# A graph attention layer: one pipeline over units in place of two phases, the adjacency as a factor, and logits on 32-row tiles

**Profiler page.** How to read it: one execution, slowest core, us unless ns; L and a number is a source line. 1 busy time by engine, 2 the same in 40 slices (tenths; PEclk the granted TensorE clock), 3 DMA queues, 4 the chain that set the end, 5 groups by cost and what they waited for, 6 DMA issues and landing times.

```text
span 783.3 us, 20786 instructions
## 1 busy us (share of the span) xinstructions
PE 746.4 (95%) x7732; PEld 554.9 (71%) x7732; DVE 527.4 (67%) x1008; ACT 570.9 (73%) x860; POOL 296.6 (38%) x250
## 2 busy tenths in 40 slices
PE   5789999999999999999988999999999999999998
PEld 4557778777787777877776666667777666666775
DVE  4679998899988999889987544444444444444432
ACT  4678898888988889888896666555556666655553
POOL 1435445755557545575464221221222222121120
PEclk9799999999999999999999999999999999999999
DMA  8442343333333333433220000000000000000000
GB/s 238 106 107 76 104 108 96 99 87 94 107 99 98 85 96 105 103 95 86 65 72 2 1 28 27 27 27 27 27 26 15 19 21 27 27 27 27 27 28 28
DMA packets 61853, 50.12 MB, mean 64 GB/s; under 512 B 9984, under 2 KB 61568, under 8 KB 61824
## 3 DMA queue, kind: packets, MB, share of 16 engines
q1 hardware_dynamic: 60736, 48.67, 22.8%
q10 hardware_dynamic: 1088, 1.05, 0.4%
HBM read 16.13 MB, written 8.39 MB: 31 GB/s over the span
## 4 chain that ended last, share of the span: by engine, by line
PE 90%; DVE 3%; ACT 3%; issue 2%; DMA 1%; SPq 0%; DVEq 0%; ACTq 0%
PE front L624 16%; PE mixed L819 11%; PE back L819 11%; PE logit L624 11%; PE rough L624 10%; PE back L624 5%; PE mixed L624 5%; PE logit L703 4%; PE front L631 3%; PE rough L681 3%; PE logit L699 3%; PE logit L694 3%; PE back L734 2%; PE mixed L723 1%; PE front L644 1%
## 5 line engine op out<-in xcount | busy, mean ns | idle before, releaser
L1101 DVE TENSOR_TENSOR stack<-stack 128x512 f16<-128x512 f32 x128 | 88.2, 690 | 74.4 <-ACT stack L575 74.4
L366 POOL TENSOR_TENSOR scratch<-scratch 128x1024 f16<-128x1024 f32 x48 | 102.2, 2130 | 61.8 <-ACT scratch L482 61.1
L572 ACT ACTIVATE stack<-rough,bias_folded 128x512 f32<-128x512 f32 x64 | 43.7, 683 | 91.2 <-PE rough L624 91.2
L971 DVE TENSOR_TENSOR scratch<-scratch,weight 128x1024 f32<-128x1024 f32 x64 | 83.0, 1297 | 33.7 <-ACT scratch L493 29.8
L819 PE MATMUL mixed<-wf_hi,stack 128*128 128x256 f16 x512 | 87.2, 273 | 0.0
L819 PE MATMUL back<-wf_hi,stack 128*128 128x256 f16 x512 | 86.5, 273 | 0.0
L335 POOL TENSOR_TENSOR minus_mean<-mv,minus_one 128x4 f32<-128x4 f32 x32 | 6.3, 197 | 210.1 <-DVE mv L884 210.1
L482 ACT ACTIVATE scratch<-scratch 128x1024 f16<-128x1024 f32 x64 | 67.6, 1056 | 24.7 <-DVE scratch L971 24.7
L931 DVE TENSOR_TENSOR nT_lo<-front,nT_hi 128x512 f16<-128x512 f32 x64 | 41.1, 683 | 65.5 <-ACT nT_hi L423 65.5
L575 ACT ACTIVATE stack<-stack 128x512 f16<-128x512 f32 x128 | 80.6, 630 | 4.1
L493 ACT ACTIVATE scratch<-logit 128x1024 f32<-128x1024 f32 x64 | 65.5, 1024 | 21.9 <-PE logit L703 21.7
(11 more groups left out here) (135 smaller groups left out, 2101.0 us busy)
## 6 DMA issues: line engine op xcount, KB each, us to landing
stack<-qT SPq DMA_DIRECT2D x192, 64.0 KB, 2.0
stack<-kT SPq DMA_DIRECT2D x192, 64.0 KB, 2.1
hid<-in_x SPq DMA_DIRECT2D x16, 512.0 KB, 3.5
out<-hid SPq DMA_DIRECT2D x32, 256.0 KB, 2.2
adj_sb<-in_adj SPq DMA_DIRECT2D x16, 256.0 KB, 3.1
scratch<-in_L_gnn_Wf SPq DMA_DIRECT2D x2, 1024.0 KB, 8.4
scratch<-in_L_gnn_Wq ACTq DMA_DIRECT2D x1, 256.0 KB, 4.1
scratch<-in_L_gnn_Wk ACTq DMA_DIRECT2D x1, 256.0 KB, 6.1
```

Source lines behind the costliest of these rows:

```text
L366: pool.tensor_tensor(p_lo[j % 2], p32[j % 2], p_hi[j % 2], ALU.subtract).then_inc(p_lo_ready, 1)
L572: act.activation(h32[:, f % 4, :], hbank[f % 4], ACT.Gelu, bias=bias_folded[:, 4 + f:5 + f], scale=1.0 / WS).then_inc(gelu_done, 1)
L971: dve.tensor_tensor(p32[j % 2].rearrange("p (h q) -> p h q", q=P), e32[j % 2].rearrange("p (h q) -> p h q", q=P), graph(weight[par], j), A ...
L1101: dve.tensor_tensor(h_lo[:, f, :], h32[:, f % 4, :], h_hi[:, f, :], ALU.subtract)\
```

**Starting point.**

| What | Before |
|---|---|
| median of 3 runs (lowest to highest) | 785.0 us (784.3 to 786.18) |
| span of the profiled execution | 783.3 us |
| TensorE matmul busy (PE) | 746.4 us, 95% |
| VectorE busy (DVE) | 527.4 us, 67% |
| ScalarE busy (ACT) | 570.9 us, 73% |
| GpSimd busy (POOL) | 296.6 us, 38% |
| bytes moved by DMA | 50.12 MB, mean 64 GB/s |

**Computes.**

```python
normed = _layernorm(hidden, g1, b1)
q, k, v = (normed @ W + b, split into 8 heads, for W, b in (Wq, bq), (Wk, bk), (Wv, bv))
logits = jnp.einsum('bhnd,bhmd->bhnm', q, k) / math.sqrt(Hd)
logits = logits + (2.0 * adj - 1.0)
weights = jax.nn.softmax(logits, axis=-1)
weights = weights * (0.25 + 0.75 * adj)
weights = weights / jnp.maximum(weights.sum(axis=-1, keepdims=True), 1e-06)
attended = jnp.einsum('bhnm,bhmd->bhnd', weights, v)
hidden = hidden + attended @ Wo + bo
h2 = _layernorm(hidden, g2, b2)
ff = jax.nn.gelu(h2 @ Wf1 + bf1, approximate=False) @ Wf2 + bf2
return hidden + ff
```

**Modification.**

- Both phases become one loop over units. Iteration i holds the attention of unit i, the projections of unit i+1, the first feed-forward matmul of unit i-1 and the second of unit i-2. `core`, `nxt`, `ff1` and `ff2` switch these off at the ends.
- PSUM: `rough` and `logit` become one tensor `logit` of four banks, which holds two graphs at once; the rough logits are written where the logits will be. The feed-forward's results go through the two `front` banks, which the projections use too; before they had six banks.
- The logits have no stacking DMAs. A head has 32 rows, and each matmul reads its 32 partitions of `qT` and `kT` in place; four heads at four row offsets write into four banks. The rough logits are hi·hi alone; the logits are three matmuls per head.
- The adjacency is left out of the logits. exp(2·adj) is multiplied into the weight and into the guard; the guard is made by GpSimd from the exponential, not by ScalarE.
- GpSimd also makes every `p_lo` and the odd `h_lo`; VectorE makes `h_hi` and the even `h_lo`.

```diff
-            def rough_logits(u, j, par):
-                for h in range(H):
-                    c, r = divmod(h, HC)
-                    mm = pe.matmul(rough[:, h * P:(h + 1) * P], stack[0:3 * HD, par, 0, c, r, tok],
-                                   stack[0:3 * HD, par, 1, c, r, tok], start=True, stop=True)
+            def rough_logits(i, pr):
+                past(pe, exp_ready, i * U + 2 * pr)
+                pe.wait_ge(qk_hi, i * 4 + 4)
+                for j in range(2):
+                    tok = chunk(2 * pr + j)
+                    for c in range(DC):
+                        for r in range(HC):
+                            rows = slice(r * HD, (r + 1) * HD)
+                            mm = pe.matmul(logit_block(r, j, c), qT[rows, 0, c, tok], kT[rows, 0, c, tok],
+                                           start=True, stop=True)
                 mm.then_inc(rough_done, 1)
...
-            def logits(u, j, par):
-                for c in range(DC):
-                    pe.matmul(logit[:, c * HC * P:(c + 1) * HC * P].rearrange("p (r q) -> p r q", q=P),
-                              adj_hi[par][:, j, :], two_ident[:, :].unsqueeze(1).to_broadcast([P, HC, P]),
-                              start=True, stop=False)
-                    for r in range(HC):
-                        pe.matmul(logit[:, h * P:(h + 1) * P], stack[0:3 * HD, par, 1, c, r, tok],
-                                  stack[0:3 * HD, par, 0, c, r, tok], start=False, stop=False)
-                pe.wait_ge(shift_ready, b + 1)
-                for h in range(H):
-                    mm = pe.matmul(logit[:, h * P:(h + 1) * P], shift[:, h:h + 1].to_broadcast([P, P]),
-                                   ident_bf[:, :], start=False, stop=(h % HC == HC - 1))
+            def logits(i, pr):
+                pe.wait_ge(shift_ready, i * U + 2 * pr + 2)
+                for j in range(2):
                     for r in range(HC):
+                        for c in range(DC):
+                            s = r * DC + c
+                            pe.matmul(logit_block(r, j, c), shift[:, j, s:s + 1].to_broadcast([P, P]), ident_bf[:, :],
+                                      start=(j == 0 and c == 0), stop=False, skip_group_check=True)
+                for j in range(2):
+                    tok = chunk(2 * pr + j)
+                    for c in range(DC):
+                        for kp, qp in ((0, 0), (0, 1), (1, 0)):
+                            for r in range(HC):
+                                rows = slice(r * HD, (r + 1) * HD)
+                                mm = pe.matmul(logit_block(r, j, c), kT[rows, kp, c, tok], qT[rows, qp, c, tok],
+                                               start=False, stop=(j == 1 and c == DC - 1 and kp == 1),
+                                               skip_group_check=True)
...
+            def iteration(i, par, core=True, nxt=True, ahead=True, ff2=True, ff1=True):
+                    pe.wait_ge(gelu_done, i * FC - 2 * FC + 7)
+                    norm_transposes(0, i + 1, 0, front_bank(par, T0))
+                    pe.wait_ge(gelu_done, i * FC - 2 * FC + 8)
+                    norm_transposes(0, i + 1, 1, front_bank(par, T1))
+                    logits(i, 0)
+                    pe.wait_ge(norm_T_lo[0], i * 2 + 3)
+                    ff2_piece(i - 2, 0, front_bank(par, O0))
+                    rough_logits(i, 1)
+                    pe.wait_ge(norm_T_lo[0], i * 2 + 4)
+                    ff2_piece(i - 2, 1, front_bank(par, O1))
+                    logits(i, 1)
+                    pe.wait_ge(out_ready, i * 2 - 3)
+                    qk_piece(i + 1, 0, front_bank(par, Q0))
+                    mix_values(i, 0, par)
+                    pe.wait_ge(out_ready, i * 2 - 2)
+                    qk_piece(i + 1, 1, front_bank(par, Q1))
+                    mix_values(i, 1, par)
+                    qk_piece(i + 1, 2, front_bank(par, K0))
+                    att_transposes(i, 0)
+                    qk_piece(i + 1, 3, front_bank(par, K1))
+                    adj_transposes(i + 1, front_bank(par, AD))
+                    project(i, 0)
+                    val_piece(i + 1, 0, front_bank(par, V0))
+                    pe.wait_ge(adj_taken, i + 2)
+                    norm_transposes(1, i - 1, 0, front_bank(par, L0))
+                    mix_values(i, 2, par)
+                    val_piece(i + 1, 1, front_bank(par, V1))
+                    pe.wait_ge(norm_T_lo[1], i * 2 - 1)
+                    norm_transposes(1, i - 1, 1, front_bank(par, L1))
+                    mix_values(i, 3, par)
+                    rough_logits(i + 1, 0)
+                    pe.wait_ge(val_lo, i * 2 + 4)
+                    ff1_piece(i - 1, 0, front_bank(par, F0))
+                    att_transposes(i, 1)
+                for f in range(1, FC):
+                        if f >= 2:
+                            pe.wait_ge(gelu_done, i * FC - FC + f - 1)
+                        ff1_piece(i - 1, f, front_bank(par, F0 + f))
+                    if core and f == 2:
+                        project(i, 1)
...
+            def guard(b, j, par):
+                s = j % 2
+                pool.wait_ge(exp_ready, b + 1)
+                past(pool, mixed_done, b - 1)
+                pool.tensor_tensor(e_guard[s][:, :].rearrange("p (h q) -> p h q", q=P),
+                                   e32[s][:, :].rearrange("p (h q) -> p h q", q=P),
+                                   adj_guard[par][:, j, :].unsqueeze(1).to_broadcast([P, H, P]), ALU.mult)\
+                    .then_inc(guard_ready, 1)
```

More of the change, by code:

```diff
@@ L59, in gnn_layer @@
     EXP_SCALE = 1.0 / (WS * WS)
-    assert N == P and T == 512 and UNITS % 2 == 0
+    assert N == P and T == 512 and UNITS % 2 == 0 and UNITS >= 8 and FC == 8
+    T0, T1, O0, O1, Q0, Q1, K0, K1, AD, V0, L0, V1, L1, F0 = range(14)
     ctx = ExitStack()
@@ L105, in gnn_layer @@
[L105 to L110, removed]
+        nrm = [sb(f"nrm{k}", [P, U, D]) for k in range(2)]
+        bn = [sb(f"bn{k}", [P, U, 6]) for k in range(2)]
+        mv = [sb(f"mv{k}", [P, U, 2]) for k in range(2)]
+        var_eps = [sb(f"var_eps{k}", [P, U]) for k in range(2)]
@@ new lines, in gnn_layer @@
+        rstd = [sb(f"rstd{k}", [P, U]) for k in range(2)]
+        minus_mean = [sb(f"minus_mean{k}", [P, U]) for k in range(2)]
+        offset = [sb(f"offset{k}", [P, U]) for k in range(2)]
+        nT = [(sb(f"nT_hi{k}", [P, DC, T], F16), sb(f"nT_lo{k}", [P, DC, T], F16)) for k in range(2)]
+        adj_sb = sb("adj_sb", [P, U, P])
+        adj_exp = sb("adj_exp", [P, U * P])
+        adj_mix = sb("adj_mix", [P, U * P])
+        adj_guard = [sb(f"adj_guard{p}", [P, U, P]) for p in range(2)]
@@ L123, in gnn_layer @@
[L123 to L129, removed]
@@ L130, in gnn_layer @@
-        raw_f2 = scratch[:, 4 * DC * D + DC * FF:4 * DC * D + DC * FF + FC * D].rearrange("p (c n) -> p c n", c=FC)
-        assert 4 * DC * D + DC * FF + FC * D <= 6 * W1
+        e32 = [sb(f"e32_{s}", [P, W1]) for s in range(2)]
+        p32 = [sb(f"p32_{s}", [P, W1]) for s in range(2)]
+        p_hi = [sb(f"p_hi{s}", [P, W1], F16) for s in range(2)]
+        p_lo = [sb(f"p_lo{s}", [P, W1], F16) for s in range(2)]
+        e_guard = [sb(f"e_guard{s}", [P, W1], BF16) for s in range(2)]
         denom, recip = sb("denom", [P, H]), sb("recip", [P, H])
@@ L154, in gnn_layer @@
[L154 to L166, removed]
@@ L209, in gnn_layer @@
[L209 to L215, removed]
-        block = ctx.enter_context(nc.Block())
[L219 to L232, removed]
@@ L234, in graph, with logit_block, logit_of, front_bank @@
-        def graph(ap4, j):
-            return ap4[:, j, :].unsqueeze(1).to_broadcast([P, H, P])
+        def logit_block(r, j, c):
+            at = r * 512 + (j * DC + c) * P
+            return logit[:, at:at + P]
+        def logit_of(j):
+            return logit[:, :].rearrange("p (r j c q) -> p r j c q", r=HC, j=2, c=DC)[:, :, j, :, :]
+        def front_bank(par, n):
+            return front[(par + n) % 2]
+        def head_of(s):
+            return (s % DC) * HC + s // DC
+        x_loaded, adj_loaded = sem("x_loaded"), sem("adj_loaded")
@@ new lines, in gnn_layer @@
+        stats_done = [sem(f"stats_done{k}") for k in range(2)]
+        moments = [sem(f"moments{k}") for k in range(2)]
+        eps_added = [sem(f"eps_added{k}") for k in range(2)]
+        rstd_ready = [sem(f"rstd_ready{k}") for k in range(2)]
+        offset_ready = [sem(f"offset_ready{k}") for k in range(2)]
+        normed = [sem(f"normed{k}") for k in range(2)]
+        bias_added = [sem(f"bias_added{k}") for k in range(2)]
+        norm_T = [sem(f"norm_T{k}") for k in range(2)]
+        norm_T_hi = [sem(f"norm_T_hi{k}") for k in range(2)]
@@ new lines, in gnn_layer, with past, steady @@
+        block = ctx.enter_context(nc.Block())
+        def past(engine, semaphore, value):
+            if not (isinstance(value, int) and value <= 0):
```

(219 more changed lines are left out.)

923 lines of the change are left out of this document (298 added, 625 removed).

**Outcome.** The edit cost 15.7% of the run time.

The changed kernel takes 908.8 us (median of 4 runs, 904.09 to 909.6) against 784.75 us (four runs of the kernel before): the ratio is 1.157, with a 95% interval of 1.153 to 1.160. It is slower by 124 us, where 766 us was forecast.

A forecast was written before the change was run, and what follows sets the result against it. The prediction took TensorE to bound both phases: 785 us before, less 40 us saved in the logits, plus 21 us of new waits, gives 766 us. Range 726 to 815 us; faster 0.61, within 0.2% 0.06, slower 0.33.

The forecast's parts named there:

- TensorE would gain 40 us from the logits: Logit steps on TensorE: adjacency matmuls go, four tiles overlap; saving 54 us, or 30 us at 25 ns a matmul; 40 taken.
- The rival by which the tiles run one after another: Logit tiles: 4,096 columns cost 107 us, logits 27 us more than before, total about 833 us; slower overall given 0.33.
- the new waits would cost 2 us a unit, 21 us more in all: TensorE waits on shared banks and GpSimd's work: 2 us a unit against 0.7, 21 us over 16 units.
- work moved to GpSimd costs only GpSimd's own time: Guard and p_lo of four graphs on GpSimd: eight operations near 2.1 us in a unit.
- waits cost only their own length: TensorE's waits: bubbles added as 2 us a unit against 0.7; granted clock read as 1.00 in both old phases.
- the ends neither gain nor lose: Start and end of the merged loop: no net gain or loss, though nothing fills attention's waits in iteration 0.

**Why the prediction was wrong.**

*The cause.* The change made TensorE wait at the handoffs to VectorE and back. Its idle time rose from 36.9 to 148.1 us, which is 111 of the 124 us, and behind many of these waits its granted clock fell from 2.4 to 1.2 GHz (147 us at half clock, 17 us before). The slower matmuls cost some 62 us, by subtraction: busy time rose by 13 us, where the logits alone take some 49 us less. Together they outweigh that saving. The same instructions of the changed kernel, with VectorE's list and one place of ScalarE's reordered, took 856.2 us instead of 908.8; with the guard moved from GpSimd to ScalarE as well (its adjacency factor left out), 838.8 us. So 70 us were waits made by the order of the lists (53) and by the load of GpSimd and its delaying of VectorE (17), with what the clock lost behind them.

*That TensorE would gain 40 us from the logits: right.* The forecast priced the steps between 27 us (four tiles at once) and 51 us (25 ns a matmul), beside 27 us of shift that stays. In the trace after, the tiled matmuls take 18 ns each at full clock, and the steps of all 64 graphs 65 us. That is 37 us less than the 102 us that the forecast read from the chain's shares, and 49 us less than the 114 us that the starts of the old matmuls give; 40 lies between. The rival by which the tiles run one after another, with 833 us, did not come true: the time came out beyond it for another reason.

*That the new waits would cost 2 us a unit, 21 us more in all: the step that failed.* They cost 5.6 us in each of iterations 2 to 13, and 111 us more over the run. The forecast named the right place, banks that are freed only when ScalarE and VectorE have read them, but took the length of the reading operation, 673 and 741 ns, and did not follow what stands ahead of it in its list. No engine was full after the change (VectorE 70%, GpSimd 66%), and still TensorE waited, since a list runs in order. VectorE held the division of the first graph behind two weightings of later graphs, and TensorE waited about 2 us for it in each iteration, 42.6 us in all. Reordering there alone brought the kernel to 868.1 us. At the start of every second iteration VectorE's reading of a shared bank stood behind three other operations, a wait of 1.85 us.

*That work moved to GpSimd costs only GpSimd's own time: wrong.* The eight operations of a unit that make the guard and the low part of the weights were priced at 2.1 us of GpSimd each. VectorE's weighting took 1.62 us in the mean after the change against 1.30 before, and 3.15 us, in the run with both lists reordered, when it fell together with a bias addition on GpSimd; with the guard off GpSimd as well it took 1.24 us in the mean, and 1.22 us in that place. This is also why removing the wait at the start of an iteration by itself gave only 7 us (901.5 us): the work came earlier and met the GpSimd operation, and the next wait grew from 42.6 to 57.4 us. The Trainium skill's page "SBUF — State Buffer", in "SBUF: two separate sides", says that VectorE and GpSimd share a port pair as an exclusive lock, which an operation of VectorE with two SBUF inputs meets when GpSimd's operation reads SBUF. The 3.15 us beside 1.22 us agrees.

*That waits cost only their own length: wrong; the sum has no term for the clock.* The forecast took the granted clock of 1.00 in both old phases as given. The old phases rarely let TensorE stop for more than 0.7 us at a time; after the change it stopped for 1.8 to 2.4 us several times in a loop body, and behind such a wait the matmuls ran at half pace for a while, which cost about 1.7 us more. With 152 useless matmuls of 512 columns put into two of these waits, the kernel took 888.7 us instead of 908.8: more work, less time, with the mean clock up from 0.919 to 0.934.

*That the ends neither gain nor lose: wrong.* The first two iterations took 96 us with TensorE busy for 61 us and at a granted clock of 0.78. They have no feed-forward, or only its first half, to fill the waits of attention, and in the first of them VectorE prepared the feed-forward weights ahead of a step that TensorE waited 10.1 us for. By subtraction the start, these two and the last iterations make some 59 of the 124 us. With both lists reordered and the guard off GpSimd they took some 24 us less, so a part of this loss has the same causes; no run changed the ends alone.

*What stays open.* At 838.8 us the kernel was still 54 us slower than before, although its logits take less. Some 18 us of that are in iterations 2 to 13 (47.5 us each against 46.0), where half of TensorE's standing still is at the jump of the loop, with no releaser named; some 36 us are at the start and the end. No run took either away, and the causes there stay open.

**What to carry to other kernels.**

A pipeline that mixes all kinds of work is paid for where the engines hand over: price the chain of each wait through the lists as written, with what stands ahead of the needed operation in its engine's list, not by busy shares. Where TensorE bounds the kernel, count an idle stretch of about 2 us nearly twice when the clock is seen to fall behind it, and check that an operation moved to GpSimd does not run beside one of VectorE with two SBUF operands. Putting what the bounding engine needs next at the head of the helpers' lists was worth 53 us here, with the same instructions.

**What had not been expected of the hardware.**

The jump back to the head of the loop costs TensorE more than before: 2.1 us at the jump and 1.6 us some 14 matmuls later, in the mean of five passes, with no releaser.

```profile
449.53 1.09 PE L511 MATMUL front<-ident,nrm 128*128 128x128 f32 x8 [2.36 <-issue]
...
452.86 0.37 PE L565 MATMUL logit<-ident_bf,shift 128*128 128x128 bf16 x2 [1.91 <-issue]
```

Between 100 and 360 us, in the loop of the attention phase before, no wait of TensorE was longer than 0.65 us, with a jump or without:

```profile
PE mixed L624 <- issue: 7.4, 12, 0.6
```

TensorE's list for one pass of the loop grew from some 656 matmuls (two units at 328) to 1,072 (two iterations at 536), and the instruction queue moved 81 packets in place of 20:

```profile
q8 instruction: 81, 1.33, 0.6%
```

That the longer list is fetched anew at each jump would fit, but was not tried.

The activation tables of the exponential and of the Gelu are now swapped twice in an iteration, 1.28 us each, 30 loads in the span against 2 before; ScalarE stands still longer than that in each iteration, and no wait of TensorE was traced to a load; no run did without them.
